# Multiplying tiles of 125 table rows as 128 columns of weights

**Trace summary.** One profiled execution on the slowest core, in us unless ns is written; L12 is line 12 of the kernel. 1 busy time (PEld: TensorE's weight loads), 2 busy tenths in 40 slices (PEclk: granted clock), 3 DMA queues, 4 the chain that ended last, 5 costly groups with the idle time before them and its releaser, 6 DMA issues.

```text
span 1559.9 us, 16328 instructions
## 1 busy us (share of the span) xinstructions
PE 1526.6 (98%) x6764; PEld 1229.7 (79%) x6764; DVE 467.4 (30%) x443; ACT 273.0 (17%) x405; POOL 174.2 (11%) x146
## 2 busy tenths in 40 slices
PE   6999999999999999999999999999999899999998
PEld 5888888888887777777777777777887777787775
DVE  4311122111122231142222331101345544435350
ACT  3111131111221131131111221111112221222121
POOL 0000000000000000000000023200004434435330
PEclk9999999999999999999999999999999999999999
DMA  7422144222243253263222352423216656647440
GB/s 286 159 100 77 69 136 169 104 101 98 76 176 99 72 199 107 73 220 99 99 99 72 109 210 98 131 96 100 94 70 212 202 185 192 203 147 245 137 161 2
DMA packets 72666, 206.09 MB, mean 132 GB/s; under 512 B 6536, under 2 KB 27144, under 8 KB 71584
## 3 DMA queue, kind: packets, MB, share of 16 engines
q1 hardware_dynamic: 16760, 86.86, 16.0%
q0 software_dynamic: 18432, 67.12, 13.5%
q10 hardware_dynamic: 37416, 51.32, 10.0%
HBM read 155.09 MB, written 50.18 MB: 132 GB/s over the span
## 4 chain that ended last, share of the span: by engine, by line
PE 94%; DMA 2%; DVE 2%; POOL 1%; issue 1%; ACT 0%; SPq 0%; POOLq 0%; ACTq 0%; DVEq 0%
PE bank L809 30%; PE bank L811 30%; PE bank L810 30%; PE bank L893 3%; DMA stage<-half,ids_now 2%; PE bank L928 1%; POOL stage L423 1%; DVE stage L748 1%; PE bank L938 0%; DMA stage<-x_pieces_in 0%; DMA stage<-w_blocks_in 0%; DVE stage L757 0%; PE bank L867 0%; PE bank L909 0%; DVE x_lo L771 0%
## 5 line engine op out<-in xcount | busy, mean ns | idle before, releaser
L809 PE MATMUL bank<-x_hi,w_hi 128*128 128x500 f32 (+2 forms) x904 | 356.3, 394 | 13.1 <-DVE w_lo L333 13.1
L809 PE MATMUL bank<-w_hi,x_hi 128*125 128x512 f32 x928 | 365.6, 394 | 0.3 <-DVE w_lo L333 0.3
L810 PE MATMUL bank<-w_lo,x_hi 128*125 128x512 f32 x928 | 365.2, 394 | 0.0
L811 PE MATMUL bank<-w_hi,x_lo 128*125 128x512 f32 x928 | 365.1, 393 | 0.0
L811 PE MATMUL bank<-x_hi,w_lo 128*128 128x500 f32 (+2 forms) x904 | 352.9, 390 | 0.0
L810 PE MATMUL bank<-x_lo,w_hi 128*128 128x500 f32 (+2 forms) x904 | 352.7, 390 | 0.0
L635 DVE CAST x_hi<-stage 128x2000 fp32r<-128x2000 f32 (+1 forms) x57 | 69.3, 1217 | 501.0 <-PE bank L811 482.2
L809 PEld LDWEIGHTS bank<-x_hi,w_hi 128*128 128x128 f32 x904 | 172.6, 191 | 47.3 <-issue 13.6
L809 PEld LDWEIGHTS bank<-w_hi,x_hi 128*125 128x125 f32 x928 | 171.7, 185 | 44.4 <-issue 0.7
L811 PEld LDWEIGHTS bank<-w_hi,x_lo 128*125 128x125 f32 x928 | 171.7, 185 | 43.9
L810 PEld LDWEIGHTS bank<-w_lo,x_hi 128*125 128x125 f32 x928 | 172.2, 186 | 42.9
(11 more groups left out here) (63 smaller groups left out, 864.5 us busy)
## 6 DMA issues: line engine op xcount, KB each, us to landing
stage<-x_pieces_in SPq DMA_DIRECT2D x29, 1000.0 KB, 5.5
half<-small ACTq DMA_DIRECT2D x116, 250.0 KB
stage<-w_blocks_in SPq DMA_DIRECT2D x52, 512.0 KB, 4.3
hidden_t<-small ACTq DMA_DIRECT2D x40, 250.0 KB
stage<-hidden_t SPq DMA_DIRECT2D x10, 1000.0 KB, 5.2
tanh_t<-small ACTq DMA_DIRECT2D x40, 250.0 KB
stage<-tanh_t SPq DMA_DIRECT2D x10, 1000.0 KB, 4.8
stage<-fold_pieces_in SPq DMA_DIRECT2D x8, 1024.0 KB, 4.8
```

The lines of the kernel that those rows point to most:

```text
L809: pe.matmul(out, s_hi, m_hi, start=start, stop=False)
L810: pe.matmul(out, s_hi, m_lo, start=False, stop=False)
L811: return pe.matmul(out, s_lo, m_hi, start=False, stop=stop)
```

**Old kernel.**

- time, median of 3 (lowest to highest): 1554.71 us (1547.64 to 1557.87)
- span of the profiled execution: 1559.9 us
- TensorE matmul busy: 1526.6 us (98%)
- TensorE weight load busy: 1229.7 us (79%)
- VectorE, ScalarE, GpSimd busy: 467.4, 273.0, 174.2 us (30%, 17%, 11%)
- chain that ended last, share on TensorE: 94%
- mean granted TensorE clock: 0.995
- DMA, mean over the span: 132 GB/s

**Reference program.**

```python
e = stack([tbl_f[ids[:, f]] for f in range(8)], axis=1)         # (2048, 8, 1024)
t = tanh(relu(e[:, [2, 3]] @ Wn1 + bn1) @ Wn2 + bn2)            # replaces fields 2 and 3
and_out = relu(concat(iv[:, a], iv[:, b]) @ Wa1 + ba1) @ Wa2 + ba2   # pairs (0, 1), (2, 3)
or_out  = relu(concat(iv[:, 4], iv[:, 5]) @ Wo1 + bo1) @ Wo2 + bo2
z = (and_out.sum(1) + or_out + iv[:, 6] + iv[:, 7]) / 5
h = relu(concat(z, dense_ctx) @ W_top1 + b_top1)
y = relu(h @ W_top2 + b_top2) @ W_top3                          # (2048, 1)
```

**Modification.** Each of the two tiles of a piece is given to TensorE as 128 columns of weights. The first tile takes columns 0 to 127 of the buffer and the second columns 125 to 252. The bank is written on all 128 partitions. What reads the bank is not changed and reads 125 partitions. The second tile's last three columns lie behind the piece's 250 columns in the buffer and hold what was there before. The fold stages share the line; their tile is 128 columns already.

```diff
                                 side, tile = (j // 2, j % 2) if s.kind == "rows" else (0, j)
-                                rows = slice(tile * s.tile, (tile + 1) * s.tile)
+                                rows = slice(tile * s.tile, tile * s.tile + P)
                                 cols = slice(side * WIDE, (side + 1) * WIDE)
-                                out = bank[g % 4][0:s.tile, :]
+                                out = bank[g % 4][:, :]
                                 stationary = x_hi[:, buffer, kb, rows], x_lo[:, buffer, kb, rows]
                                 moving = (w_hi[:, kb, cols], w_lo[:, kb, cols]) if s.kind == "rows" else (z_hi[:, kb, :], z_lo[:, kb, :])
```

**Predicted.** The prediction took TensorE's pace between matmul starts to bound the kernel where the change acts. Saving 2,784 x 5.0 ns = 13.9 us from 1554.7 us gave 1541 us, 0.9% less, within 1535 to 1557.

**After the run.** Change in run time: -0.87%.

| | before | after |
|---|---|---|
| time, median of 7 runs each | 1553.05 us | 1538.46 us |
| lowest to highest | 1544.69 to 1559.02 | 1532.65 to 1547.78 |
| span of the profiled execution (its time) | 1559.9 us | 1541.3 us (1543.12 us) |
| half-table stage, first matmul to first of the next stage | 646.7 us | 632.8 us |
| columns stage, first matmul to the end of the stage | 437.9 us | 431.7 us |

The ratio is 0.9913 (95% interval 0.9883 to 0.9942), so the change gives 0.9%: 13.5 us, with 9 to 18 us inside the interval.

The account below looks back on a forecast made before the run.

Parts of the forecast that it names:

- What bounds the stage: Half-table stage: TensorE's pace between matmul starts sets the time; three passes of 928 matmuls have almost no idle before them.
- gain of 5.0 ns a matmul: Half-table stage, both tiles: 2,784 matmuls each save 5.0 ns, 13.9 us in all, on the path.
- The other tile keeps its odd start: Half-table stage, tile from column 125: stays 1.5 ns above the other tile's 226.4 ns, so 227.9 ns a matmul.
- The way to a slower kernel that it named: Tile from column 125: its 128-column load crosses one more memory boundary, 6 ns a step, 1,392 times, no gain elsewhere: 1563 us.
- If width is the cause: Half-table stage: if the weights' width sets the pace, the tile at column 0 goes to the next stage's full-width 226.4 ns.
- The rival, that the pace belongs to the stage: Half-table stage: moving block or odd start, not width, sets the pace; nothing changes, near 1555 us; no chance of its own.

**Why the prediction was right in its time and wrong in one step.**

**What bounds the stage: right.** The prediction said that the half-table stage goes at the pace of TensorE's matmul starts, and that the other engines wait for it. After the change 360 us of that stage hold 1,589 matmuls where they held 1,553, and the stage takes 632.8 us in place of 646.7. One small thing it had at nothing: TensorE's own waits in the stage grew by about 1.2 us.

**The time: right, and to the last digit by luck.** It said 13.9 us off, 1541 us, 0.9%. Measured were 13.9 us off the stage in the trace and 1538.46 us, a ratio of 0.9913 (0.9883 to 0.9942). That the 13.9 us agree is luck: its gain of 5.0 ns a matmul was 0.5 ns too small, 1.3 us over 2,784 matmuls, and the waits that it left out took about as much back.

**The main cause.** The step between matmul starts fell to 226.7 ns on both tiles, from 233.2 ns on the tile from column 0 and 231.1 ns on the tile from column 125: 1,392 x 6.5 + 1,392 x 4.4 ns = 15.2 us, less about 1.2 us of waits, chiefly for the next weights' low parts, that the faster stage ran into. With only the first tile at full width its step fell to 227.7 ns while the second stayed at 231.2, the stage took 639.1 us and the kernel's ratio was 0.9956 (0.9931 to 0.998): half the change, half the gain.

**The step that failed: "The other tile keeps its odd start", at 1.5 ns.** The prediction took the 1.5 ns between the two tiles' steps as a price of starting at column 125, and kept it for the kernel after. It read the two the wrong way round: the tile from column 0 was the slower, 233.2 ns against 231.1. And at full width both go at 226.7 ns, whichever column they start from. The estimate of 5.0 ns a matmul for both tiles came near the measured mean of 5.5 because 6.5 and 4.4 lie on both sides of it. The way to a slower kernel that it named, a 128-column load from column 125 that lengthens that tile's step by 6 ns, did not come about either: the step fell by 4.4 ns.

**"If width is the cause": only half of it.** The prediction gave the gain to the width of the weights alone. Full width is enough for the fast pace, but 125 columns are not slow by themselves. In a kernel that changed the width from segment to segment, segments of 125 columns whose tiles started at columns 0 and 128, or both at 0, kept 226.7 ns when a full-width segment of the same stage stood before them. When all of the stage had 125 columns and only the columns stage stood ahead (128 columns of weights, but 500 moving columns, at 223.3 ns), the same groups of 125 columns from 0 and 128 stepped at 233.3 ns all through (stage 649.6 us). And wherever 125 columns started at column 125 with 512 moving columns, that tile stepped at 231.1 to 231.3 ns, also behind groups at the fast pace, and a tile of 125 columns behind it stepped at 233.2 ns. So two things held the kernel before slow, and each was enough. Its groups of 125 columns came in slow behind the columns stage, and no such group found the fast pace by itself in a stage of nothing else; with the starts made even and the width left at 125 nothing was won. And the start at column 125 would have lost the fast pace in every second group. Full width keeps the fast pace at that start and pulls it back: in the kernel with only the first tile at full width, that tile's group opened with five slow steps and then went at 226.7 ns.

**The rival, that the pace belongs to the stage: fell.** It said that the pace comes with the moving block or the odd start, so that nothing would change. The same stage, with moving blocks of the same shape, ran at both paces within one execution, and with the odd start kept both tiles went at 226.7 ns after the change.

**The weight load is not what shortened.** Its record grew from 185 to 188 ns. With 32 columns it took 108 ns and the step was still 231.7 to 233.2 ns. The Trainium skill (TensorE: Matmul & The Clock Gate, on LDWEIGHTS) says that a load's time goes with its number of columns, about P / 1.2 ns. By that rule 128 columns would take about 107 ns, an estimate. The trace agrees in the slope, 80 ns for the 96 columns from 32 to 128, and not in the size, 188 ns; the measured one holds here. The same page, on Fast Weight Load, has a quicker load switched on at 128 weights for types that are not FP32. The trace lists these operands as f32, and no quicker load shows: the 128-column load is the longer one, 188 ns against 185.

**What is no part of the change.** Of the 18.6 us between the two profiled spans, 6.2 us lie in the columns stage, which runs ahead of the half-table stage and is untouched by the change. It stepped at 226.7 ns in one profile and at 223.3 in the other. A second profile of the unchanged kernel had 223.3 there too, and 646.2 us in the half-table stage.

What stays open is the mechanism inside the engine: why a start at column 125 upsets a load of 125 columns and not one of 128, and not with 504 moving columns either, where both tiles of 125 columns stepped at 226.7 ns in four of five units. The second tile of 125 columns was started at columns 0, 125 and 128 alone, so whether other starts do the same is not shown.

**What to carry to other kernels.**

Where a chain of matmuls is back to back, read the distance between starts by group, not the mean of a record: 2 to 3% can lie in it with no idle time and a full clock. Filling a narrow block of weights up to 128 columns with stale or foreign ones cost nothing here and was steadier than the exact width, as the output rows beyond it are not read; it is worth trying wherever a tile is a few columns short of 128. Before a difference between two profiles is put down to a change, look at a stage that the change does not touch.

**What the runs showed of the hardware.**

- A stream of weight loads and matmuls can go at more than one pace with the same instructions and full clock, and keep the one it has for hundreds of microseconds. The columns stage (500 moving columns, 128 of weights) stepped at 226.7 ns through one execution and at 223.3 ns through the seven others profiled, one of them of the same kernel as the first.
- With 125 columns of weights and even starts the pace depended on what ran before: 233.3 ns behind the columns stage, 226.7 behind full-width groups.
- 504 moving columns stepped like 512, at 226.7 ns, and 256 at 119 to 120 ns, all at full weight width and full granted clock. Below full width and at 512 moving columns none of twelve widths from 127 to 32 was faster than 226.7 ns, and most were slower, up to 236.
- The weight load's record goes with its width, 188 ns at 128 columns, 134 at 64 and 108 at 32. At 512 moving columns and full width it starts some 3 ns after the matmul before it and ends some 36 ns ahead of the next one. At 256 moving columns, with a step of 119 to 120 ns, it ends some 72 ns after the next one has started.
